# Five of eight chunks of a masked graph sum computed in split precision, with their parts made one slot later and a matrix ring of three

## The diff under test

Chunks 0, 1, 2, 3 and 6 are split instead of 1 and 6. The high and low parts of chunks 0 to 3 are made one slot later than their mask (in slots 1 to 4, where the sum takes them at the end); those of chunk 6 stay in its own slot. The sum waits for the high part first and for the low part only ahead of the third product. `msg_hi` and `msg_lo` hold five chunks, each written by two instructions. The ring `a_f` has three buffers instead of four.

```diff
--- before.py
+++ after.py
@@ -44,9 +44,11 @@
 SOFF = 4
 BANK = 512
 WARM_UP = 22
-ABUF = 4
+ABUF = 3
 KEEP_WARM = 10
-SPLIT = (1, 6)
+SPLIT = (0, 1, 2, 3, 6)
+NS = len(SPLIT)
+RUN = 4
 
 
 W_C1 = 0
@@ -112,8 +114,8 @@
         a_f = [sb(f"a_f{k}", [P, N]) for k in range(ABUF)]
         a_hi = sb("a_hi", [P, N], F32R)
         a_lo = sb("a_lo", [P, N], F32R)
-        msg_hi = [sb(f"msg_hi{p}", [P, 2, P], F32R) for p in range(2)]
-        msg_lo = [sb(f"msg_lo{p}", [P, 2, P], F32R) for p in range(2)]
+        msg_hi = [sb(f"msg_hi{p}", [P, NS, P], F32R) for p in range(2)]
+        msg_lo = [sb(f"msg_lo{p}", [P, NS, P], F32R) for p in range(2)]
         ab = sb("ab", [P, 4, T])
         c_f = sb("c_f", [P, 4, T])
         c_hi = sb("c_hi", [P, N], F32R)
@@ -221,10 +223,12 @@
             rows = out[g].rearrange("(q p r) d -> p r q d", q=NR, r=4)[:, r]
             return rows, y_out[:, r * NR:(r + 1) * NR, :]
 
+        LAST_IN = [max(c for c in range(NC) if c % ABUF == k) for k in range(ABUF)]
         hn_last = h_f[:].rearrange("p r u -> p (r u)")[:, 0:N]
         def split_chunks(t):
 
-            return t.rearrange("p (c d) -> p c d", c=NC)[:, SPLIT[0]:SPLIT[1] + 1:SPLIT[1] - SPLIT[0], :]
+            chunks = t.rearrange("p (c d) -> p c d", c=NC)
+            return ((slice(0, RUN), chunks[:, 0:RUN, :]), (slice(RUN, NS), chunks[:, SPLIT[RUN]:SPLIT[RUN] + 1, :]))
 
         z_last = ab[:].rearrange("p r u -> p (r u)")
         half = [slice(h * N // 2, (h + 1) * N // 2) for h in range(2)]
@@ -401,11 +405,13 @@
                         pe.wait_ge(n_lo_set, b)
                 if c in SPLIT and not first:
                     k = SPLIT.index(c)
-                    pe.wait_ge(msg_lo_set, b)
-                    pe.wait_ge(a_lo_set, 2 * b + k - 1)
-                    for w, a in ((msg_hi[p], a_hi), (msg_lo[p], a_hi), (msg_hi[p], a_lo)):
+                    pe.wait_ge(msg_lo_set, 2 * b)
+                    pe.wait_ge(a_hi_set, NS * (b - 1) + k + 1)
+                    for n, (w, a) in enumerate(((msg_hi[p], a_hi), (msg_lo[p], a_hi), (msg_hi[p], a_lo))):
+                        if n == 2:
+                            pe.wait_ge(a_lo_set, NS * (b - 1) + k + 1)
                         for o, r in zip(banks(ps_n), banks(a)):
-                            mm = pe.matmul(o, w[:, k, :], r, start=False, stop=False)
+                            mm = pe.matmul(o, w[:, k, :], r, start=(c == 0 and n == 0), stop=False)
                 else:
                     pe.wait_ge(masked, b * NC + c + 1)
                     for o, r in zip(banks(ps_n), banks(a_f[c % ABUF])):
@@ -678,16 +684,19 @@
         @block.scalar
         def _(act):
             def exps(b, c, first):
-                if not (first and c < ABUF):
+                if c >= ABUF:
                     act.wait_ge(nmp_done, b * NC + c - ABUF + 1)
+                elif not first:
+                    act.wait_ge(nmp_done, (b - 1) * NC + LAST_IN[c] + 1)
                 act.wait_ge(scores_ready, b * NC + c + 1)
                 act.activation(a_f[c % ABUF][:], ps_s[:], ACT.Exp, scale=-1.0).then_inc(exp_done, 1)
 
             def a_high(b, c):
-                if c == SPLIT[1]:
-                    act.wait_ge(nmp_done, b * NC + SPLIT[0] + 1)
+                k = SPLIT.index(c)
+                if k > 0:
+                    act.wait_ge(nmp_done, b * NC + SPLIT[k - 1] + 1)
                 else:
-                    act.wait_ge(nmp_done, (b - 1) * NC + SPLIT[1] + 1)
+                    act.wait_ge(nmp_done, (b - 1) * NC + SPLIT[-1] + 1)
                 act.wait_ge(masked, b * NC + c + 1)
                 act.copy(a_hi[:], a_f[c % ABUF][:]).then_inc(a_hi_set, 1)
 
@@ -744,7 +753,8 @@
                     act.wait_ge(nmp_done, (n - 1) * NC)
                 act.activation(msg[p][:], msg_f, ACT.Relu).then_inc(msg_set, 1)
                 if rounded:
-                    act.activation(msg_hi[p][:], split_chunks(msg_f), ACT.Relu).then_inc(msg_hi_set, 1)
+                    for k, chunks in split_chunks(msg_f):
+                        act.activation(msg_hi[p][:, k, :], chunks, ACT.Relu).then_inc(msg_hi_set, 1)
 
             def both_operands(n):
                 act.wait_ge(aug_ready, n + 1)
@@ -815,8 +825,8 @@
                     if c == NC - 1 and last:
                         c_full(b, True)
                         c_high(b, True)
-                    if c == SPLIT[0] and not first:
-                        a_high(b, c)
+                    if c in (1, 2, 3) and not first:
+                        a_high(b, c - 1)
                     if c == 0 and first:
                         msg_high(0, 0, False, False)
                         h3_high(b, False)
@@ -840,7 +851,7 @@
                         msg_high(b + 1, 1 - p, not first, True)
                     if c == 6 and not last:
                         ee_high(b + 1, True)
-                    if c == SPLIT[1] and not first:
+                    if c == 6 and not first:
                         a_high(b, c)
                     if c == 7 and not last:
                         both_operands(b + 1)
@@ -914,15 +925,16 @@
                                   ALU.mult).then_inc(masked, 1)
 
             def a_low(b, c):
-                dve.wait_ge(a_hi_set, 2 * b + SPLIT.index(c) - 1)
+                dve.wait_ge(a_hi_set, NS * (b - 1) + SPLIT.index(c) + 1)
                 dve.tensor_tensor(a_lo[:], a_f[c % ABUF][:], a_hi[:].bitcast(F32),
                                   ALU.subtract).then_inc(a_lo_set, 1)
 
             def msg_low(n, p):
                 dve.wait_ge(msg_set, n + 1)
-                dve.wait_ge(msg_hi_set, n)
-                dve.tensor_tensor(msg_lo[p][:], split_chunks(msg[p][:]), msg_hi[p][:].bitcast(F32),
-                                  ALU.subtract).then_inc(msg_lo_set, 1)
+                dve.wait_ge(msg_hi_set, 2 * n)
+                for k, chunks in split_chunks(msg[p][:]):
+                    dve.tensor_tensor(msg_lo[p][:, k, :], chunks, msg_hi[p][:, k, :].bitcast(F32),
+                                      ALU.subtract).then_inc(msg_lo_set, 1)
 
             def messages_and_s(n, prev, gates_before, s_only=False):
 
@@ -1194,7 +1206,7 @@
                 if c == 5:
                     messages_and_s(b + 1, True, False)
                     score_rows(b + 1)
-                if c == SPLIT[1]:
+                if c == 6:
                     msg_low(b + 1, 1 - p)
                 if c == 7:
                     y_inner(b, p)
@@ -1212,7 +1224,9 @@
                 mask(b, c)
                 if c == 6:
                     norm_measure(b - 1, (0, NC))
-                if c in SPLIT:
+                if c in (1, 2, 3):
+                    a_low(b, c - 1)
+                if c == 6:
                     a_low(b, c)
                 if c == 0:
                     c_low(b - 1)
@@ -1241,8 +1256,8 @@
                     if c == 0:
                         y_outer(b - 1, 1 - p)
                     mask(b, c)
-                    if c == SPLIT[0]:
-                        a_low(b, c)
+                    if c in (1, 2, 3):
+                        a_low(b, c - 1)
                     if c == 0:
                         c_low(b - 1)
                         n_low(b - 1)
```

## The computation

```python
s = x @ w_se.T + b_se
sq = jnp.sum(s * s, axis=-1)
dist = sq[:, :, None] + sq[:, None, :] - 2.0 * jnp.einsum('bnd,bmd->bnm', s, s)
A = jnp.exp(-dist) * mask
msg = jax.nn.relu(x @ w_msg.T + b_msg)
x_nmp = jnp.einsum('bnm,bmd->bnd', A, msg)          # the sum over nodes
x_in = jnp.concatenate([x_conv, x_nmp], axis=-1)    # x_conv: two convolutions over nodes (1 and 17 taps)
gi = x_in @ w_ih.T + b_ih
gh = x @ w_hh.T + b_hh
...
x = _layernorm(x + (1.0 - z) * nn_ + z * x)         # r, z, nn_: gates from gi and gh
```

## Baseline

| what | value |
|---|---|
| time, median of 3 runs | 414.15 us (413.55 to 414.22) |
| the profiled execution: time, span | 414.82 us, 412.8 us |
| TensorE busy, share of the span | 400.6 us, 97% |
| VectorE busy | 297.0 us, 72% |
| ScalarE busy | 221.6 us, 54% |
| GpSimd busy | 152.7 us, 37% |
| rounding a chunk, `a_hi` (L692, ScalarE), 14 times | mean 1047 ns |
| low part of a chunk, `a_lo` (L918, VectorE), 14 times | mean 1223 ns |
| mask of a chunk (L913, VectorE), 64 times | mean 1529 ns, 1205 to 2611 |
| unsplit matmuls of the sum (L412), 200 records | 93.9 us |
| mean granted TensorE clock | 0.993 of full speed |

### Profiler output for the unedited kernel

One profiled execution on the slowest core, in us unless ns is written; L12 is line 12 of the kernel. 1 busy time (PEld: TensorE's weight loads), 2 busy tenths in 40 slices (PEclk: granted clock), 3 DMA queues, 4 the chain that ended last, 5 costly groups with the idle time before them and its releaser, 6 DMA issues.

```text
span 412.8 us, 6236 instructions
## 1 busy us (share of the span) xinstructions
PE 400.6 (97%) x2146; PEld 317.5 (77%) x2146; DVE 297.0 (72%) x518; ACT 221.6 (54%) x276; POOL 152.7 (37%) x109
## 2 busy tenths in 40 slices
PE   8999899999999999999999999999999999999991
PEld 8867687787787787778778787877877887787780
DVE  6999853879456985569737696469855698455885
ACT  2972665347744585437754377534863468442542
POOL 1006402476044631466014760447414562112102
PEclk9999999999999999999999999999999999999997
DMA  6644252214613344312731227132452236320011
GB/s 233 263 148 154 62 202 94 95 59 128 231 51 102 103 136 169 102 54 98 251 105 52 100 102 254 51 102 64 146 197 78 75 102 192 116 66 38 0 51 51
DMA packets 21823, 48.24 MB, mean 117 GB/s; under 512 B 2352, under 2 KB 11440, under 8 KB 21680
## 3 DMA queue, kind: packets, MB, share of 16 engines
q1 hardware_dynamic: 21808, 48.06, 35.1%
HBM read 43.85 MB, written 4.19 MB: 116 GB/s over the span
## 4 chain that ended last, share of the span: by engine, by line
PE 85%; DVE 9%; ACT 2%; issue 2%; POOL 1%; ACTq 0%; POOLq 0%; DVEq 0%
PE ps_c L438 25%; PE ps_m L382 24%; PE ps_n L412 18%; PE ps_s L394 6%; PE ps_n L408 4%; PE ps_m L506 2%; DVE a_f L913 2%; PE ps_n L610 2%; PE ps_m L552 1%; PE ps_s L513 1%; POOL rstd L1385 1%; PE ps_s L506 1%; ACT d_hi L712 0%; ACT a_f L684 0%; ACT gates L808 0%
## 5 line engine op out<-in xcount | busy, mean ns | idle before, releaser
L913 DVE TENSOR_TENSOR a_f<-a_f,adj_ring 128x1024 f32<-128x1024 f32 x64 | 97.8, 1529 | 81.9 <-ACT a_f L684 81.9
L684 ACT ACTIVATE a_f<-ps_s 128x1024 f32<-128x1024 f32 x64 | 65.8, 1028 | 100.0 <-PE ps_s L394 99.6
L412 PE MATMUL ps_n<-a_f,msg 128*128 128x512 f32 x200 | 93.9, 592 | 0.0
L438 PE MATMUL ps_c<-d_hi,w_hi 128*128 128x256 f32 x320 | 89.1, 286 | 0.3 <-ACT d_hi L712 0.2
L438 PE MATMUL ps_c<-d_lo,w_hi 128*128 128x256 f32 x320 | 88.2, 283 | 0.0
L438 PE MATMUL ps_c<-d_hi,w_lo 128*128 128x256 f32 x320 | 88.0, 283 | 0.0
L438 PEld LDWEIGHTS ps_c<-d_hi,w_hi 128*128 128x128 f32 x320 | 59.3, 189 | 5.9 <-issue 1.5
L438 PEld LDWEIGHTS ps_c<-d_lo,w_hi 128*128 128x128 f32 x320 | 59.4, 188 | 2.1
L438 PEld LDWEIGHTS ps_c<-d_hi,w_lo 128*128 128x128 f32 x320 | 59.5, 189 | 1.1
L394 PE MATMUL ps_s<-score_r,score_l 128*128 128x512 f32 x128 | 56.8, 524 | 0.0
L412 PEld LDWEIGHTS ps_n<-a_f,msg 128*128 128x128 f32 x200 | 35.3, 189 | 25.3 <-issue 24.0
(11 more groups left out here) (231 smaller groups left out, 767.7 us busy)
## 6 DMA issues: line engine op xcount, KB each, us to landing
adj_ring<-adjT_in SPq DMA_DIRECT2D x64, 512.0 KB, 3.4
x_f<-xT_in SPq DMA_DIRECT2D x8, 512.0 KB, 3.8
x_gate<-xT_in SPq DMA_DIRECT2D x8, 512.0 KB, 4.7
out<-gates SPq DMA_DIRECT2D x32, 128.0 KB, 1.9
gates<-w_c_in SPq DMA_DIRECT2D x1, 1024.0 KB, 5.7
msg<-w_hh_in SPq DMA_DIRECT2D x1, 192.0 KB, 6.8
msg<-w_ih_in SPq DMA_DIRECT2D x1, 192.0 KB, 6.6
x_gate<-w_ih_in SPq DMA_DIRECT2D x1, 192.0 KB, 6.8
```

The source lines that it names most:

```text
L412: mm = pe.matmul(o, msg[p][:, c * P:(c + 1) * P], r, start=(c == 0), stop=(c == NC - 1))
L438: return pe.matmul(ps_c[:, at:at + T], w_at(w_lo if s == 2 else w_hi, k, t), (d_lo if s == 1 else d_hi)[:, d, t:t + T], start=begins, stop ...
L684: act.activation(a_f[c % ABUF][:], ps_s[:], ACT.Exp, scale=-1.0).then_inc(exp_done, 1)
L913: dve.tensor_tensor(a_f[c % ABUF][:], a_f[c % ABUF][:], adj_ring[:, c % SLOTS, :], ALU.mult).then_inc(masked, 1)
```

## Forecast, written ahead of the run

The prediction took TensorE, busy 97% of the span, to bound the kernel. Waits of 10 to 18 us against 7.1 us saved gave a net loss of 3 to 11, likeliest 7: 421 us, range 410 to 427.

## Measured

Slower: a run takes 2.8% more time than it did.

The changed kernel took 426.22 us (425.98 to 426.81, 4 runs), against 414.19 us before (413.55 to 414.45, 4 runs): 1.028 times as long, 95% interval 1.027 to 1.030.

A forecast was written before the change was run, and what follows sets the result against it.

The forecast's parts named there:

- The saving: On TensorE's chain, 21 newly split chunks of the sum cost 1.38 us instead of 1.72 each: 7.1 us less.
- The wait in slot 3: In each middle batch, chunk 2's low part on VectorE follows GpSimd's operation, ending at 174.5; TensorE waits 1.1 us.
- The wait in slot 4: In each middle batch, GpSimd's difference goes before VectorE's low part of chunk 3; TensorE waits 0.6 to 1.9 us.
- That the matter ends there: In each middle batch, only waits in slots 3 and 4 were summed, 10 to 18 us over six batches.
- The ring of three costs nothing: Three buffers instead of four add no time, since the chunk three back is summed one slot earlier.
- The strongest way to the other side: VectorE goes from mask straight to low part; only about 0.5 us wait, in slot 4; 410.5 us; faster given 0.2.
- the likeliest sum: Waits in slots 3 and 4 of six middle batches, less the 7.1 us saved: likeliest net 7 us slower.

## Review

### Why the prediction came out as it did

The main cause of the measured outcome: splitting chunks 2 and 3 puts two more subtractions on VectorE just where it and GpSimd both work between SBUF tiles, and there the two go one after the other. TensorE, which had almost no idle time, therefore waits 2.64 us in slots 3 to 6 of every middle batch, and 0.51 us in slot 0 for the low part of the messages, which grew with the number of split chunks: 3.15 us of waits for 1.05 saved. With chunks 2 and 3 left unsplit, and all else as changed, the kernel took 413.4 us against 414.5 before; with all five split 426.2.

- *The saving* (0.34 us a chunk, 7.1 us in all) was right: an unsplit chunk takes 1.72 us on the chain and a split one 1.38, before and after.
- *The wait in slot 3* (TensorE waits 1.1 us, since VectorE's low part of chunk 2 comes in line behind GpSimd's) was right in its mechanism and a little small in its size: the slot lost 1.36 us, of which the profile shows 1.08 as idle. (The mask of chunk 3 ended 1.08 us after GpSimd's x_lo in the kernel before, and not 1.2 as read there; and VectorE was not short of time in slot 3 as such, it idled 3.99 us ahead of that mask. Room was short behind it.) The order was shown by changing nothing but it. With GpSimd made to wait until that low part was done, the subtraction took 1.21 us instead of 2.32, GpSimd's own operation 1.31 instead of 2.28, and the kernel 419.3 us instead of 426.2. The Trainium skill, "SBUF — State Buffer", section "SBUF: two separate sides", says that of a VectorE operation with two SBUF inputs and a GpSimd operation that reads SBUF, the one that starts first holds a shared port pair for its whole instruction while the other blocks. The traces agree: in the changed kernel the four operations that meet in slot 3 end at 175.00, 176.07, 177.25 and 178.32 us, one after the other, and x_lo, the first, takes 2.42 us with VectorE's mask in line behind it; two engines that slowed each other evenly would not give this.
- *The wait in slot 4* (0.6 to 1.9 us, as GpSimd's difference goes ahead of the low part of chunk 3) is a step that failed. VectorE was in line first, at 183.44 us against 183.80, and TensorE waited only 0.47 us. The step had held the `h_f` that GpSimd's difference reads to its old time. It came 1.2 us later after the start of slot 3: 1.0 as slot 3 itself was longer, and 0.2 by the rounding copy of chunk 3 on ScalarE, which had been taken to have room.
- *That the matter ends there* failed too, and by more. The sum had no wait behind slot 4. GpSimd had to stand back there; its difference took 2.01 us instead of 1.29, its list went on 0.7 us late, and the next mask waited for it (3.30 us instead of 2.5). Behind that mask TensorE waited 0.27 us in slot 5 for `ps_s`, which VectorE empties after it, and 0.54 us in slot 6 for VectorE's addition of the convolution. With chunk 3 alone unsplit again, these and the wait of slot 4 were gone and the kernel took 420.2 us.
- *A term left out of the sum*: the low part of the messages grew from 0.42 to 0.90 us, at the end of VectorE's list for slot 6, where the prediction counted no cost. It had one, in slot 0, where TensorE waits for what VectorE does next. With three, four and five chunks split slot 0 grew as it did: 0.21 us more gave a slot longer by 0.23 us, 0.35 gave 0.33, 0.48 gave 0.51 (in six batches about 3 us). Put at the end of the list for slot 7 it cost nearly as much (425.8 us), by way of ScalarE; put in slot 1, where VectorE idles, it gave TensorE no wait, and the kernel took 421.6 us.
- *The ring of three costs nothing* was right: alone, 414.51 us against 414.52.
- *The strongest way to the other side* (VectorE keeps its turn from the mask to the low part, 410.5 us) had the right lever and the wrong sum. With the order forced so, slot 3 was as short as hoped for, give or take 0.2 us, but the waits of the other slots stayed.

So the sum had the direction and the leading term, and was short at 421 us against 426.2 because it looked at slots 3 and 4 only: 0.27 + 0.54 + 0.51 = 1.3 us a batch, 7.9 us in six, lay in slots 5, 6 and 0. Slots 3 and 4 themselves came to 1.36 + 0.47 = 1.8 us a batch where the likeliest sum had 1.1 + 1.25, which took some 3 us back. That the stated range, up to 427 us, still holds the measured time is in part luck: it had room for 18 us of waits in slots 3 and 4, where 11 us fell, and the other 7.9 us came from places that it did not look at.

### What to carry to other kernels

When an operation is added to an engine off the critical path, follow that engine's list until it next idles, and those of the engines that share something with it, and check every point at which the bounding engine takes something from them; here four further waits stood behind the first. Where VectorE and GpSimd both work between SBUF tiles, add their times instead of laying them over one another, and decide by a semaphore which goes first: one such wait, and no work less, was worth 6.9 us here. An operation that only has to be ready later belongs where its engine idles: 4.6 us here.

### What the runs showed of the hardware

When both engines had an operation in line, they were done in the order in which their records start: GpSimd's x_lo (172.58 us), VectorE's mask (173.46), GpSimd's next one (174.97), VectorE's low part (176.00), and so in every middle batch. That order is also one of turn and turn about, and no run here tells the two apart. An operation that stands in line is shown as running, so durations of 2.3 and 3.3 us are 1.1 to 1.2 us of work; the ends tell the order. Operations of VectorE that read PSUM for one of their two inputs were not held up where this was seen: one beside GpSimd's d_lo took 1.22 us in the kernel before (from 172.53 us), and one beside GpSimd's difference took 0.74 us in the changed kernel (from 184.58 us), as its like did with no GpSimd operation near it.
